# The last three shared-expert tiles of an MoE layer, taken together with the weights stationary, and their down products moved behind all gate and up products

### What is the reference?

```python
xn = _layernorm(x)
s  = _L1_attn_ref(xn, ...)      # log-space scan over time, then layernorm
g  = silu(_L1_ffn_ref(xn, ...))
out = x + s * g

# _L1_ffn_ref: E = 8 experts, K = 1, D = 256, F = 512, 1024 tokens
gate   = sigmoid(top-1 router logit)
routed = (silu_mul((x * gate) @ w_gate_up[e])) @ w_down[e]      # e: the token's expert
shared = silu_mul(x @ shared_gate_up) @ shared_down             # every token
return routed + shared
# silu_mul(h): g, u = split(h); silu(g) * u
```

### Which lines change?

Tiles 5, 6 and 7 no longer run as three steps of 128 rows. Four steps (20 to 23) take their place; each holds a 128-column piece of the shared gate and up weights stationary and moves the 384 tokens of the three tiles past it. The silu and the product are then 384 wide, and their result already stands with the inner features on the partitions, so that these tiles have no transposes and no copy of a transposed result. The four products go to `tail_inn`, which reuses the buffers `inn_sb` and `innT_sb`. The three down products come after step 23, in banks BD, B7 and BT[0], and VectorE adds the routed rows straight from each bank (`last_rows`) for all three tiles. The order in which results are finished, LAST, is changed too.

```diff
--- before.py
+++ after.py
@@ -321,6 +321,7 @@
         act_sb = [MB[:, k * FF:(k + 1) * FF] for k in range(2)]
         inn_sb = [MB[:, 1024 + k * FF:1024 + (k + 1) * FF] for k in range(2)]
         innT_sb = [MB[:, 2048 + k * FF:2048 + (k + 1) * FF] for k in range(2)]
+        tail_inn = [inn_sb[0], innT_sb[0], inn_sb[1], innT_sb[1]]
         RW = D + 1
         xb = [MB[:, at:at + RW] for at in (3072 + 2 * RW, 3072 + 3 * RW)]
         OB = 4
@@ -342,15 +343,18 @@
 
 
         A0 = 5
-        M = NT + NBLK
+        STEPS = 4
+        M = A0 + NBLK + STEPS
+        TAIL = (NT - A0) * P
         EARLY = 4
         CUM, SCAN, SUM, MEAN, SQUARE, BACK = 4, 10, 12, 13, 15, 17
-        LAST = ((0, 2), (2, 2), (6, 1), (4, 1), (5, 1), (7, 1))
+        LAST = ((0, 2), (2, 2), (4, 1), (5, 1), (6, 1), (7, 1))
         is_block = lambda m: A0 <= m < A0 + NBLK
         LASTB = A0 + NBLK - 1
-        downs_in = lambda m: () if m < 2 or m == LASTB + 2 else (LASTB - 1, LASTB) if m == LASTB + 1 else (m - 2,)
+        downs_in = lambda m: () if m < 2 or m > LASTB + 1 else (LASTB - 1, LASTB) if m == LASTB + 1 else (m - 2,)
         blocks_in = lambda m: (0, 1) if m == A0 - 1 else (m + 2 - A0,) if A0 <= m < A0 + NBLK - 2 else ()
-        tile_of = lambda m: m if m < A0 else m - NBLK
+        tail_of = lambda t: LASTB + 1 + t - A0
+        tail_bank = lambda t: (BD, B7, BT[0])[t - A0]
         BG, BU, BT, BD, B7 = (0, 1), (2, 3), (4, 5), 6, 7
         KH = (4, 5, 2, 6, 7, 0, 1, 3)
 
@@ -726,6 +730,11 @@
                 dve.wait_ge(sem("s_silu"), m + 1)
                 if m == 1:
                     dve.wait_ge(sem("s_scat0"), 64)
+                if m > LASTB:
+                    c = m - LASTB - 1
+                    dve.wait_ge(sem(("s_hT", "s_down")[c % 2]), LASTB + c // 2)
+                    tt(tail_inn[c][:, 0:TAIL], act_sb[m % 2][:, 0:TAIL], ps[:, BU[m % 2], 0:TAIL], ALU.mult).then_inc(sem("s_h"), 1)
+                    return
                 if m >= 2:
                     dve.wait_ge(sem("s_hT"), m - 1)
                 tt(inn_sb[m % 2], act_sb[m % 2], ps[:, BU[m % 2], :], ALU.mult).then_inc(sem("s_h"), 1)
@@ -741,7 +750,7 @@
                 if m + 2 in (MEAN, SQUARE):
                     dve.wait_ge(sem("s_tot"), 1 if m + 2 == MEAN else 2)
                 if not is_block(m):
-                    dst = y[:, tile_of(m), :]
+                    dst = y[:, m, :]
                 else:
                     k = m - A0
                     if k >= OB:
@@ -845,9 +854,9 @@
                 tell(tt(y[:, v, :], y[:, v, :], routed[:, v, :], ALU.add), "s_ffn")
 
             def last_rows(t):
-                dve.wait_ge(sem("s_down"), M - NT + t + 1)
+                dve.wait_ge(sem("s_down"), tail_of(t) + 1)
                 dve.wait_ge(sem(f"s_gathered{t // 2}"), 16)
-                tt(y[:, t, :], ps[:, BD, 0:D], routed[:, t, :], ALU.add).then_inc(sem("s_acc"), 1)
+                tt(y[:, t, :], ps[:, tail_bank(t), 0:D], routed[:, t, :], ALU.add).then_inc(sem("s_acc"), 1)
 
             def result(n):
                 t, tiles = LAST[n]
@@ -858,13 +867,13 @@
 
             with_routed(0, 2)
             with_routed(2, 2)
+            with_routed(4, 1)
+            last_rows(5)
+            result(0)
             last_rows(6)
-            result(0)
-            with_routed(4, 1)
-            dve.wait_ge(sem("s_acc"), M - 2)
-            with_routed(5, 1)
+            result(1)
             last_rows(7)
-            for n in range(1, 6):
+            for n in range(2, 6):
                 result(n)
 
 
@@ -1225,20 +1234,20 @@
                 act.wait_ge(sem("s_gu"), m + 1)
                 if m >= 2:
                     act.wait_ge(sem("s_h"), m - 1)
-                A(act_sb[m % 2], ps[:, BG[m % 2], :], ACT.Silu).then_inc(sem("s_silu"), 1)
+                w = FF if m <= LASTB else TAIL
+                A(act_sb[m % 2][:, 0:w], ps[:, BG[m % 2], 0:w], ACT.Silu).then_inc(sem("s_silu"), 1)
                 for k in blocks_in(m):
                     rows_in(k)
-                if m > EARLY:
+                if EARLY < m <= LASTB + 1:
                     inner_turned(m - 1)
                 piece(m)
-            inner_turned(M - 1)
             joined = 0
             for t, w in LAST:
-                if t < 6:
+                if t < A0:
                     joined += 1
                     act.wait_ge(sem("s_ffn"), joined)
                 else:
-                    act.wait_ge(sem("s_acc"), M - NT + t + 1)
+                    act.wait_ge(sem("s_acc"), tail_of(t) + 1)
                 A(y[:, t:t + w, :], y[:, t:t + w, :], ACT.Silu).then_inc(sem("s_g1"), 1)
 
 
@@ -1538,9 +1547,31 @@
                     return SH[:, at:at + n]
                 return EXP[:, ds(expert[m] * FX + at, n)]
 
+            def tail_step(m):
+
+                c = m - LASTB - 1
+                pe.wait_ge(sem("s_silu"), m - 1)
+                pe.wait_ge(sem("s_h"), m - 1)
+                for w, bank in ((0, BG[m % 2]), (1, BU[m % 2])):
+                    for k in range(DK):
+                        at = k * 2 * FF + w * FF + c * P
+                        last = mm_(ps[:, bank, 0:TAIL], SH[:, at:at + P], xnT[:, k, A0 * P:TOK], start=(k == 0), stop=(k == 1))
+                last.then_inc(sem("s_gu"), 1)
+
+            def tail_down(t):
+                if t == A0:
+                    pe.wait_ge(sem("s_acc"), LASTB + 1)
+                    pe.wait_ge(sem("s_hback_used"), 4)
+                    pe.wait_ge(sem("s_hT_sb"), LASTB + 1)
+                for c in range(STEPS):
+                    pe.wait_ge(sem("s_h"), LASTB + 2 + c)
+                    last = mm_(ps[:, tail_bank(t), 0:D], tail_inn[c][:, (t - A0) * P:(t - A0 + 1) * P],
+                               weight(M - 1, DK * 2 * FF + c * D, D), start=(c == 0), stop=(c == 3))
+                last.then_inc(sem("s_down"), 1)
+
             def gate_up(m):
                 if not is_block(m):
-                    rows = lambda k: xnT[:, k, tile_of(m) * P:(tile_of(m) + 1) * P]
+                    rows = lambda k: xnT[:, k, m * P:(m + 1) * P]
                 else:
                     b = m - A0
                     pe.wait_ge(sem("s_xbT_sb"), b + 1)
@@ -1606,11 +1637,14 @@
                 if m == A0:
                     pe.wait_ge(sem("s_wexp"), 32 * E)
                     pe.wait_ge(sem("s_eid"), 1)
-                gate_up(m)
+                if m > LASTB:
+                    tail_step(m)
+                else:
+                    gate_up(m)
                 if m != A0 - 1:
                     for k in blocks_in(m):
                         rows_in(k)
-                if m >= 1:
+                if 1 <= m <= LASTB + 1:
                     turn_inner(m - 1)
                 if m == A0 - 1:
                     for k in blocks_in(m):
@@ -1618,9 +1652,8 @@
                 for n in downs_in(m):
                     down(n)
                 piece(m)
-            turn_inner(M - 1)
-            down(M - 2)
-            down(M - 1)
+            for t in range(A0, NT):
+                tail_down(t)
 
 
 def layouts(i):
```

### Where does the old version spend its time?

One profiled execution on the slowest core, in us unless ns is written; L12 is line 12 of the kernel. 1 busy time (PEld: TensorE's weight loads), 2 busy tenths in 40 slices (PEclk: granted clock), 3 DMA queues, 4 the chain that ended last, 5 costly groups with the idle time before them and its releaser, 6 DMA issues.

```text
span 497.3 us, 8329 instructions
## 1 busy us (share of the span) xinstructions
PE 453.3 (91%) x2408; PEld 301.7 (61%) x2408; DVE 317.7 (64%) x1087; ACT 260.7 (52%) x669; POOL 199.1 (40%) x278
## 2 busy tenths in 40 slices
PE   4997997998899999989989989999979999999992
PEld 2754555665567667656666668854546566666562
DVE  5279987468377777869999925447452366423477
ACT  2633226556377676759788840146962267344122
POOL 2089209557467767651111001007801364221230
PEclk9998899899979999999999999999989999999998
DMA  8990270788701101010000049394200011110022
GB/s 274 212 261 0 56 188 0 117 119 107 124 4 43 44 9 35 3 44 2 3 0 0 2 158 388 131 355 152 86 22 21 22 42 44 47 39 21 23 90 100
DMA packets 35784, 42.15 MB, mean 85 GB/s; under 512 B 10176, under 2 KB 29760, under 8 KB 35232
## 3 DMA queue, kind: packets, MB, share of 16 engines
q1 hardware_dynamic: 34640, 38.64, 30.0%
q0 software_dynamic: 1104, 3.02, 1.7%
HBM read 27.22 MB, written 6.04 MB: 67 GB/s over the span
## 4 chain that ended last, share of the span: by engine, by line
PE 57%; DVE 14%; ACT 10%; SPq 9%; issue 6%; POOL 3%; DMA 1%; DVEq 0%; ACTq 0%; POOLq 0%
PE ps L1554 13%; PE ps L1568 7%; SPq L411 6%; PE ps L1483 6%; PE ps L1248 4%; PE ps L1320 3%; PE ps L233 3%; PE ps L226 3%; PE ps L1365 3%; PE ps L1466 3%; ACT R L279 3%; SPq L401 3%; PE ps L225 2%; PE ps L1261 2%; DVE EXP L255 2%
## 5 line engine op out<-in xcount | busy, mean ns | idle before, releaser
L269 POOL TENSOR_SCALAR MB<-MB,ri 128x128 f32<-128x128 f32 (+1 forms) x128 | 68.5, 549 | 46.4 <-DVE ri L261 45.8
L279 ACT ACTIVATE MB<-MB,mx 128x128 f32<-128x128 f32 (+1 forms) x128 | 57.1, 447 | 55.3 <-DVE mx L246 55.0
L246 DVE CUSTOM_DVE_ANT_0 MB<-ps,tables 128x128 f32<-128x128 f32 (+1 forms) x128 | 40.4, 353 | 30.2 <-PE ps L226 29.9
L1554 PE MATMUL ps<-EXP,rope_feat 128*128 x120 | 54.2, 594 | 0.2 <-issue 0.2
L279 ACT ACTIVATE R<-R,mx 128x128 f32<-128x128 f32 (+1 forms) x128 | 48.7, 445 | 9.9 <-DVE mx L246 9.7
L731 DVE TENSOR_TENSOR MB<-MB,ps 128x512 f32<-128x512 f32 x23 | 15.8, 686 | 57.1 <-ACT MB L1228 28.2
L1228 ACT ACTIVATE MB<-ps 128x512 f32<-128x512 f32 x23 | 13.7, 598 | 61.4 <-PE ps L1554 61.3
L255 DVE COPY EXP<-ps 128x384 f32<-128x384 f32 x80 | 43.8, 548 | 2.0 <-PE ps L233 2.0
L246 DVE CUSTOM_DVE_ANT_0 R<-ps,tables 128x128 f32<-128x128 f32 (+1 forms) x128 | 39.1, 354 | 4.1 <-PE ps L226 2.7
L878 POOL TENSOR_TENSOR rstd<-ve,half_neg 128x2 f32<-128x2 f32 x12 | 9.2, 771 | 78.2 <-DVE ve L488 78.2
L1320 PE MATMUL ps<-EXP,y 128*128 128x512 f32 x64 | 35.7, 640 | 4.3 <-DVE q_tail L562 1.8
(11 more groups left out here) (252 smaller groups left out, 1042.8 us busy)
## 6 DMA issues: line engine op xcount, KB each, us to landing
EXP<-in_w_gu SPq DMA_DIRECT2D x8, 1024.0 KB, 11.1
R<-R SPq DMA_DIRECT2D x64, 64.0 KB, 2.0
EXP<-in_w_dn SPq DMA_DIRECT2D x8, 512.0 KB, 11.7
EXP<-in_w_nope SPq DMA_DIRECT2D x1, 2048.0 KB, 10.4
EXP<-in_w_o SPq DMA_DIRECT2D x1, 2048.0 KB, 14.5
EXP<-xn SPq DMA_DIRECT2D x16, 128.0 KB, 4.6
EXP<-EXP SPq DMA_DIRECT2D x16, 128.0 KB, 4.7
MB<-sorted_rows SPq DMA_DIRECT2D x15, 128.5 KB, 2.0
```

What stands on the lines that cost most here:

```text
L246: last = nc.vector.tensor_tensor_reduce(out=c.scr[l % c.scr_depth][:, lo:hi], in0=ps[:, c.banks[l % c.depth], lo:hi], in1=mask[:, lo:hi], ...
L269: last = nc.gpsimd.tensor_scalar(v[:, lo:hi], v[:, lo:hi], ri[:, at, k + q:k + q + 1], 1.0, ALU.mult, ALU.mult)
L279: last = nc.scalar.activation(c.prob[l % c.prob_depth][:, lo:hi], c.scr[l % c.scr_depth][:, lo:hi], ACT.Exp, bias=c.least(l, q), scale=-1. ...
L1554: last = mm_(ps[:, bank, :], rows(k), weight(m, k * 2 * FF + w * FF, FF), start=(k == 0), stop=(k == 1))
```

### What were the times without the change?

| | |
|---|---|
| time, median of 3 runs (lowest to highest) | 496.67 us (495.32 to 498.12) |
| the profiled execution's own time, its span | 499.41 us, 497.3 us |
| TensorE matmul busy over the span | 453.3 us, 91% |
| VectorE busy over the span | 317.7 us, 64% |
| 470 to 480 us: TensorE, VectorE, granted clock | 9.14 us, 5.96 us, 1.00 |
| 480 to 490 us: TensorE, VectorE, granted clock | 8.18 us, 9.28 us, 1.00 |
| 490 to 498 us: TensorE, VectorE, granted clock | 0.11 us, 4.87 us, 0.75 |

### What did the forecast say?

VectorE's queue was taken to set the start of the closing work: 479.05 + 3.6 + 1.1 = 483.8 us instead of 486.13, a gain of 2.3 us. The forecast was 494.4 us, range 492.8 to 496.4 us.

### Did it help?

Change in run time: -0.5%.

| | before | changed |
|---|---|---|
| median of 20 runs each, side by side (lowest to highest) | 497.38 us (494.36 to 501.29) | 495.09 us (491.71 to 498.93) |
| ratio to before, 95% interval | | 0.995 (0.9927 to 0.9972) |
| profiled execution: span | 497.3 us | 493.3 us |
| TensorE matmul busy, VectorE busy over the span | 453.3 us, 317.7 us | 449.8 us, 317.6 us |

What follows compares the result with a forecast made beforehand.

Steps and rivals of the forecast that it cites:

- VectorE sets the start of the closing work, not TensorE: Before the closing work: TensorE's last step ends about 481.5 us, VectorE's queue 483.8, so VectorE sets the start.
- the first product of the shortened steps: Step 21's product on VectorE: starts at 476.75 us, where the old step 21's stood at 478.61.
- The removed transposes, copies and bank waits were mostly hidden behind VectorE's backlog: Last 30 us: the removed work and waits were mostly hidden; closing work starts at 483.8 instead of 486.13 us.
- The prediction's sum: VectorE ahead of the closing work: 479.05 + 3.6 + 1.1 = 483.8 us, a gain of 2.3 us.
- an unbroken chain: VectorE's closing work: almost without a gap to the end, the same set of operations, beginning 2.3 us earlier.
- The gather doesn't hold the closing work: Gather before the closing work: issued from 480.7 us, first landed 2.4 us later, moves 0.9 us forward, doesn't hold it.
- The prediction's strongest way to a slower result: Last down products: TensorE pauses, clock falls to 0.75, products end near 494 us, total about 498 us; slower had chance 0.07.
- The gain lies at the edge of half a per cent: Whole kernel: gain just under half a per cent; chances 0.40 faster by over 0.5%, 0.53 within 0.5%, 0.07 slower.

### Why was the prediction right in its sum and wrong in one of its reasons?

**The measured outcome and its cause.** The change makes the kernel 0.5% faster (ratio 0.995, interval 0.9927 to 0.9972, about 2.5 us). In the traces the end of the kernel, from the first matmul on tiles 5 to 7 to the last VectorE operation, shrinks from 29.72 to 27.14 us. The main cause is that VectorE's closing work (adding the routed rows, multiplying, adding the residual) starts 2.40 us earlier, 18.32 instead of 20.72 us after that matmul; the closing work itself shrinks by 0.18 us. The change has two parts. One is the regrouping: four steps of 384 columns with the weights stationary in place of three of 512, with all three down products behind them. The other is how these down products are taken up: from a bank each, with the routed rows added straight from the bank (the direct adds) and in a new order of results. Two more kernels lie between the kernel before and the changed one (us, counted from that first matmul):

| | closing work starts | closing work takes | end length |
|---|---|---|---|
| kernel before | 20.72 | 9.00 | 29.72 |
| kernel before with three banks, the direct adds and the new order of results | 19.79 | 8.83 | 28.62 |
| changed kernel with one bank for the three down products, the rest as it is | 18.33 | 10.52 | 28.85 |
| changed kernel | 18.32 | 8.82 | 27.14 |

The whole gain at the start is there with one bank already (18.33 us). The separate banks don't move the start; they keep the closing work from growing by 1.7 us. Put into the kernel before, banks, direct adds and order bring 1.10 us, of which 0.93 are an earlier start. Most of that, 0.78 us, is a copy that no longer stands in VectorE's queue, and the changed kernel has no such copy with one bank either. So the two parts overlap, and their gains can't be added; with the second part in place the regrouping is worth the other 1.48 us. The regrouping with one bank and the old order of results was not run.

**VectorE sets the start of the closing work, not TensorE: right, and shown.** The prediction said that the first product of the shortened steps would start about 1.9 us earlier, and that from there on VectorE's own queue (the products and two passes of the normalization) would set the start, a gain of 2.3 us. The traces have 1.81 us for that product and 2.40 us for the start of the closing work. The 1.81 us are two steps on TensorE, each about 0.85 us shorter, and 0.1 us of a narrower silu. The other 0.59 us are VectorE's shorter queue, of which more below. With 1.3 us of transposes put back on TensorE behind that product, the end length was 27.18 us against 27.14. With 1.7 us of matmul columns added on TensorE ahead of it, it was 28.85 us, the full 1.7 us longer. So TensorE's time counts where VectorE waits for it and not where VectorE has a backlog. The twelve transposes that the change takes away were not in themselves the gain. The three wide copies that it takes off ScalarE were not put back in any run.

**"The removed transposes, copies and bank waits were mostly hidden behind VectorE's backlog": wrong for one of the copies.** The transposes were hidden, as just said. The copy that was not hidden is VectorE's own. In the kernel before it empties the bank after tile 5's down product, and it stands in VectorE's queue between the product of step 22 and the last normalization (starts and durations of TensorE and VectorE in the kernel before; L731 is the product, L750 the copy, L772 the normalization, L1568 the down products, L850 the adds from the bank, L845 other adds of the closing work):

```profile
482.91 0.69 DVE L731 TENSOR_TENSOR MB<-MB,ps 128x512 f32<-128x512 f32 x1
...
483.96 0.42 DVE L750 COPY y<-ps 128x256 f32<-128x256 f32 x1 [0.37 <-PE ps L1568]
484.30 0.87 DVE L772 SCALAR_TENSOR_TENSOR R<-R,mv,tables 128x256 f32<-128x256 f32 x2
...
487.58 0.42 DVE L850 TENSOR_TENSOR y<-ps,R 128x256 f32<-128x256 f32 x1
...
488.15 1.96 PE L1568 MATMUL ps<-SH,MB 128*128 128x256 f32 x8 [1.65 <-DVE y L850]
...
489.24 0.87 DVE L845 TENSOR_TENSOR y<-y,R 128x256 f32<-128x256 f32 x2
...
490.21 0.42 DVE L850 TENSOR_TENSOR y<-ps,R 128x256 f32<-128x256 f32 x1
```

VectorE first waits 0.37 us for the down product and then copies: 1.39 us from the product to the normalization, against 0.61 in the kernel with the copy gone and the steps as they were. So this copy cost 0.78 us on the path. In the changed kernel it is gone and the products are narrower, against one product more, which gives the 0.59 us. The bank waits of the kernel before, in contrast, were mostly hidden, as the prediction said: TensorE waited 1.65 us there until VectorE had emptied the bank, but VectorE had other work between its two adds from the bank. It was done with that at 490.11 us (489.24 + 0.87) and made the second add at 490.21, and its whole closing work was 0.17 us longer than with three banks and the new order. The prediction's sum survived the wrong reading because it listed what VectorE does in the changed kernel, where the copy is absent, and set that against the measured start before; the copy's cost was inside the difference without being named.

What the prediction left out is that the new order of results needs the three banks. It took the closing work as an unbroken chain, and the three banks make that true. With one bank in the changed kernel, TensorE waited 1.55 and 0.52 us for VectorE to empty the bank, VectorE waited 0.76 us twice for the product, and the end was 1.71 us longer. The Trainium skill, PSUM — Partial Sum Buffer, section "PSUM bank collisions raise a hardware error", says that the hardware doesn't hold one engine back when TensorE writes a bank that VectorE reads, so the program has to guard the bank. The four waits just named are the price of that guard in the one-bank kernel; no run here shows a collision.

**The gather doesn't hold the closing work: right, but by 0.1 us, and for a reason too thin.** The prediction looked at the first of four transfers, with 2.4 us from issue to landing. What counts is the third, whose rows tile 4 needs; it took 4.2 us in the trace without the last normalization. With the last normalization left out VectorE reached the closing work 1.17 us earlier, and then waited 1.05 us for that transfer; the end length was 27.02 us, and with two normalizations left out 27.07 us. Tile 4's add started 19.66 and 19.70 us after the first matmul in these runs, and 19.77 us in the changed kernel. So the changed kernel ends on two limits that lie 0.1 us apart, VectorE's queue and the gather, and less VectorE work ahead of tile 4's add gives at most 0.1 us more by itself. What sets the gather's own moment (the last scatter, its issue, the load on the DMA engines) was not tried apart.

**TensorE's clock.** The prediction's strongest way to a slower result was that TensorE pauses before the last down products, runs them at a lower clock, and the end waits for them. The pause came, 1.23 us, but the clock stayed. These are stretches of the changed kernel's trace (us, TensorE busy and count, granted clock, share of DMA, GB/s):

```profile
480.00:482.00 2.00, 1.23 (x6) 1.00 0.99 296
482.00:485.00 3.00, 2.54 (x12) 1.00 0.37 125
482.40:486.70 4.30, 4.15 (x18) 1.00 0.19 64
486.00:490.00 4.00, 0.61 (x3) 0.98 0.48 160
488.10:490.20 2.10, 0.00 (x0) 0.91 0.57 191
```

The clock is full through the down products, and less only in stretches that reach past their end. They end 22.6 us after the first matmul (4.15 us from 482.46 to 486.61 us), ahead of the last add that reads them at 23.55.

**The size.** Predicted was 494.4 us from 496.67, a gain of 2.3 us. Side by side the medians were 497.38 and 495.09 us, a gain of 2.3 us, from a start 0.7 us higher. In the traces the end is 2.58 us shorter: 2.40 us of an earlier start, where 2.3 was forecast, and 0.18 us of shorter closing work, which was forecast at nothing. The gain lies at the edge of half a per cent, as was forecast; the interval of the ratio reaches to both sides of it.

### What carries over to other kernels?

Before costing what a change takes off an engine, ask of each stretch who waits for whom: here 1.7 us of TensorE work ahead of a product that VectorE waited for cost 1.7 us, and 1.3 us just behind it cost nothing. Turns at one bank are hidden only where the engine that empties it has other work between two turns: in the kernel before VectorE waited 0.1 us at its last turn, while in the changed kernel, whose order leaves less such work, one bank cost 1.7 us. So when the order of the last results is changed, look at the banks again. A copy in the queue of the engine that sets the pace counts with its wait (0.42 us of copy, 0.78 us on the path). And when a wait seems to leave slack to something else, price the last piece of a transfer that is needed, not the first.

### What did the runs show of the hardware?

Four transfers of 256 KB each, issued within 1.5 us (478.4 to 479.9 us), landed between 2.4 and 4.3 us after their issue while the DMA engines were 0.99 busy at 296 GB/s from 480 to 482 us. That the later ones queue behind the earlier is the plain reading of this, not something that a run isolated. After a pause of 1.23 us TensorE's granted clock read 1.00 in the whole stretch from 482.4 to 486.7 us. The stages ahead of the change, the same code in all kernels here, put its start anywhere from 462.05 to 465.98 us, which is more than the whole effect that was studied; read inside one trace, the distance from that start to the product of step 21 repeated within 0.01 us in five traces (11.39 and 11.40 us), and the end length within 0.04 us in the one pair of kernels that differ off the path alone (27.14 and 27.18 us).
